# Gated attention and feed-forward block: the last block's second layer in two column parts

### What does this kernel compute?

```python
x = x + tanh(g_xattn[0]) * attention(layernorm(x), ctx, ctx)    # x, ctx: 16 x 512 x 512, 16 heads, |i - j| <= 128
x = x + tanh(g_ffn[0]) * ffn(layernorm(x))

def ffn(x):                                                      # w1: 2048 x 512, w2: 512 x 2048
    h = relu(einsum('bsd,hd->bsh', x, w1) + b1)
    hq = float_quantize(h, 4, 3)                                 # fp8
    wq = float_quantize(w2, 4, 3)                                # fp8
    bq = float_quantize(b2, 5, 10)                               # fp16
    out = einsum('bsh,dh->bsd', hq, wq) + bq
    return float_quantize(out, 5, 10)                            # fp16
```

### Which lines change?

The columns of the last block's second layer are split at 352. All 16 matmuls for columns 0 to 351 run first, into the `f_bank` that this block used before; then 16 for columns 352 to 511, into `s_bank[0]`, which attention no longer uses. VectorE runs its two operations for each part, and each part is stored on its own. The last block's matmuls are issued in one go where its first slot was; VectorE's second operation follows the first directly, where it was one slot later. The other seven blocks are as they were.

```diff
+LAST_SPLIT = 352
...
+        LAST_PARTS = ((slice(0, LAST_SPLIT), f_bank[HALF * HALVES % 2]), (slice(LAST_SPLIT, D), s_bank[0]))
...
-                for n in range(BLOCKS):
+                for n in range(BLOCKS - 1):
                     if t == ffn2_done_at(n) + 2:
                         sp.wait_ge(y_done, n + 1)
                         sp.dma_start(out_rows[n], y[:, n % HALF, :]).then_inc(stored[n % HALF], 16)
-            for q in stored:
-                sp.wait_ge(q, 16 * HALVES)
+            for i, (cols, _) in enumerate(LAST_PARTS):
+                sp.wait_ge(y_done, BLOCKS + i)
+                sp.dma_start(out_rows[BLOCKS - 1][:, cols], y[:, (BLOCKS - 1) % HALF, cols]).then_inc(stored[HALF - 1], 16)
+            for i in range(HALF):
+                sp.wait_ge(stored[i], 16 * (HALVES + (1 if i == HALF - 1 else 0)))
...
+                if t == ffn2_done_at(BLOCKS - 1) + 1:
+                    n = BLOCKS - 1
+                    for i, (cols, bank_of_part) in enumerate(LAST_PARTS):
+                        dve.wait_ge(ffn2_done, n + 1 + i)
+                        if i == 0:
+                            dve.wait_ge(y_done, n - HALF + 1)
+                        nc.vector.tensor_tensor(y16[:, n % HALF, cols], bank_of_part[:, cols], b2_q[:, cols],
+                                                ALU.add).then_inc(y16_done, 1)
+                        dve.wait_ge(y16_done, n + 1 + i)
+                        if i == 0:
+                            dve.wait_ge(stored[n % HALF], 16 * (n // HALF))
+                        nc.vector.scalar_tensor_tensor(out=y[:, n % HALF, cols], in0=y16[:, n % HALF, cols], scalar=tg[:, 1:2],
+                                                       in1=x1_of(n)[:, cols], op0=ALU.mult, op1=ALU.add).then_inc(y_done, 1)
...
+                    if HALF * s + tb == BLOCKS - 1:
+                        if part == 0 and n == 0:
+                            last_block()
+                        return
...
+            def last_block():
+
+                for cols, bank_of_part in LAST_PARTS:
+                    for f in range(FT):
+                        last = nc.tensor.matmul(bank_of_part[:, cols], hq[:, f, (HALVES - 1) % 2, P:2 * P], w2_q[:, f, cols],
+                                                start=(f == 0), stop=(f == FT - 1))
+                    last.then_inc(ffn2_done, 1)
```

### What does the profiler show before the change?

The page is one execution under the profiler, slowest core; times in us unless marked ns, Lnnn a source line. Parts: engine busy times, 40 slices in busy tenths (PEclk is TensorE's granted clock), DMA queues, the critical chain, the costliest instruction groups (busy, mean ns, idle before and its releaser), DMA issues.

```text
span 244.3 us, 6745 instructions; the slowest of 8 cores (240.8 to 244.3 us)
## 1 busy us (share of the span) xinstructions
PE 225.1 (92%) x2576; PEld 170.2 (70%) x2576; DVE 148.4 (61%) x461; ACT 156.6 (64%) x428; POOL 89.6 (37%) x143
## 2 busy tenths in 40 slices
PE   6959599988877999999999999999999999999993
PEld 6915365756566888787567888875788886588851
DVE  3397647788785767687998695569756403800022
ACT  3394656767679877987867889888688631033310
POOL 7221855666838855683512221213221110000000
PEclk9977869999999999999999999999999999999999
DMA  4687574652764566336113300000110000110002
GB/s 129 177 154 178 127 188 116 192 157 88 219 208 121 159 169 165 86 96 185 27 43 92 77 11 3 0 3 0 46 47 1 3 0 3 43 43 3 0 3 86
DMA packets 12192, 21.03 MB, mean 86 GB/s; under 512 B 2240, under 2 KB 2240, under 8 KB 12160
## 3 DMA queue, kind: packets, MB, share of 16 engines
q1 hardware_dynamic: 12160, 20.59, 31.2%
HBM read 13.38 MB, written 2.10 MB: 63 GB/s over the span
## 4 chain that ended last, share of the span: by engine, by line
PE 79%; DVE 7%; ACT 7%; issue 3%; SPq 2%; DMA 1%; POOL 0%; ACTq 0%; DVEq 0%; POOLq 0%
PE f_bank L886 32%; PE f_bank L901 10%; PE o_bank L1007 8%; PE t_bank L940 7%; PE s_bank L982 6%; PE f_bank L908 3%; PE t_bank L1020 3%; PE m_bank L865 3%; PE m_bank L841 2%; ACT probs_t L579 2%; DVE masked L739 2%; PE f_bank L948 2%; ACT masked L590 1%; SPq L406 1%; SPq L396 1%
## 5 line engine op out<-in xcount | busy, mean ns | idle before, releaser
L739 DVE CUSTOM_DVE_ANT_0 masked<-s_bank,mask 128x256 f32<-128x256 f32 (+1 forms) x128 | 61.7, 488 | 28.8 <-PE s_bank L982 26.3
L579 ACT ACTIVATE probs_t<-t_bank 128x256 f32<-128x256 f32 (+1 forms) x128 | 54.8, 435 | 5.8 <-PE t_bank L940 5.3
L556 ACT ACTIVATE hq<-f_bank,b_sb 128x256 fp8e4<-128x256 f32 x64 | 30.4, 474 | 37.4 <-PE f_bank L886 37.3
L476 POOL TENSOR_SCALAR_AFFINE_SELECT probs_t<-probs_t 128x512 f32<-128x512 f32 x48 | 31.1, 663 | 63.1 <-ACT probs_t L579 62.9
L982 PE MATMUL s_bank<-keys,queries 96*128 96x256 f16 (+1 forms) x128 | 40.2, 314 | 6.2 <-DVE nmax L739 2.1
L940 PE MATMUL t_bank<-queries,keys 128*128 128x128 f16 x320 | 39.8, 223 | 5.3 <-ACT queries L583 3.8
L590 ACT ACTIVATE masked<-masked,nbias 128x256 f32<-128x256 f32 (+1 forms) x80 | 44.3, 553 | 0.2 <-DVE nbias L739 0.2
L940 PEld LDWEIGHTS t_bank<-queries,keys 128*128 128x128 f16 x320 | 24.4, 99 | 22.7 <-ACT probs_t L579 11.0
L886 PE MATMUL f_bank<-xt_hi,w_hi 128*128 128x256 f16 x256 | 38.4, 272 | 0.1
L886 PE MATMUL f_bank<-xt_hi,w_lo 128*128 128x256 f16 x256 | 38.4, 272 | 0.0
L886 PE MATMUL f_bank<-xt_lo,w_hi 128*128 128x256 f16 x256 | 38.4, 272 | 0.0
(11 more groups left out here) (101 smaller groups left out, 294.0 us busy)
## 6 DMA issues: line engine op xcount, KB each, us to landing
w_raw<-in_L_ffn_w SPq DMA_DIRECT2D x16, 256.0 KB, 3.2
y<-in_L_ffn_w SPq DMA_DIRECT2D x16, 256.0 KB, 3.0
x<-in_x SPq DMA_DIRECT2D x8, 256.0 KB, 4.3
ctx_sb<-in_ctx SPq DMA_DIRECT2D x8, 256.0 KB, 4.5
out_y<-y SPq DMA_DIRECT2D x8, 256.0 KB, 2.0
queries<-packed_q SPq DMA_DIRECT2D x14, 128.0 KB, 2.5
keys<-packed_k SPq DMA_DIRECT2D x12, 128.0 KB, 2.6
queries<-packed_q SPq DMA_DIRECT2D x14, 64.0 KB, 2.4
```

Of the source, the lines that this page charges most:

```text
L476: nc.gpsimd.affine_select(out=corner, in_=corner, compare_op=ALU.is_ge, fill=0.0, base=0, pattern=[[0, GRP], [-1 if before else 1, P]], ch ...
L556: nc.scalar.activation(hq[:, f, s % 2, :], f_bank[(f + 1) % 2][:, 0:HALF * P], ACT.Relu, bias=b1_sb[:, f:f + 1], saturate=False).then_inc( ...
L579: nc.scalar.activation(probs_t[:, u % PROBS, h % GRP, 0:width * P], tile[:, 0:width * P], ACT.Exp, scale=SCALE).then_inc(expt_done, 1)
L739: nc.vector.tensor_tensor_reduce(masked[:, m % 3, 0:width * P], tile[:, 0:width * P], mask[:, col:col + width * P], scale, BIG, ALU.add, A ...
```

### What were the times without the change?

| | us |
|---|---|
| median of 3 runs | 245.55 (243.82 to 245.6) |
| the profiled execution, span | 244.3 (the slowest of 8 cores, 240.8 to 244.3) |
| TensorE matmul busy | 225.1 (92%) |
| VectorE busy | 148.4 (61%) |
| ScalarE busy | 156.6 (64%) |
| GpSimd busy | 89.6 (37%) |
| store of one block (256 KB), issue to landing | 2.0 |
| granted TensorE clock, slowest core | 0.971 of full |

### What was predicted before the run?

The prediction took a single-file chain to bound the kernel's end: TensorE's last matmuls, VectorE's two operations, the store. Savings of 0.65 us (y) and 0.35 us (store) sum to 1.0 us off 245.55 us: 244.5 us, range 243.2 to 245.8.

### What happened to the run time?

The edit hardly moved the run time (-0.42%).

The change took the median from 245.55 us to 244.19 us, in 22 runs of each. The ratio is 0.9958, with a 95% interval of 0.9938 to 0.9978: 0.42% faster, or 1.03 us by the ratio on 245.55 us, with an interval of 0.5 to 1.5 us; the medians themselves lie 1.36 us apart. Medians here count every execution, while ratios leave out the few that any kernel runs in a slower state, such as the one of 276.8 us among the 22 of before. The profiled execution has a span of 242.8 us on its slowest core, where before had 244.3 us.

What follows compares the result with a forecast made beforehand.

Steps and rivals of the forecast that it cites:

- narrower matmuls cost at most 0.1 us: Last block on TensorE: 16 matmuls of 352 and 16 of 160 columns end no more than 0.1 us later.
- The rival of the forecast: Last block's matmuls: weight loads of 98 ns don't hide behind 160 columns, costing 0.5 us; no chance of its own given.
- 150 ns plus 1.05 ns a column: VectorE's time for an operation: a fixed 150 ns plus about 1.05 ns a column, from 256 and 512 columns.
- The forecast for y: End of VectorE's sums: part two costs 0.32 and 0.38 us, so y is complete 0.65 us sooner, near 241.15 us.
- 0.35 us less for 80 KB in rows of 640 bytes: Last store: 80 KB, not 256 KB, saves up to 0.45 us at 400 GB/s, counted as 0.35 us for short rows.
- The rival, that the second store queues behind the first: Last store: queues and moves short rows slowly, 1 us more than counted; no chance of its own given.

### Why was the prediction right?

**The main cause.** Behind the kernel's last matmul nothing ran but VectorE's two operations on 512 columns and one store of 256 KB, one after the other. With the last block in parts of 352 and 160 columns, part one's addition and gated sum ran under part two's matmuls, and y was complete 7.73 us after the start of the last two blocks' second layer instead of 8.42 us: 0.69 us. The last store carried 80 KB instead of 256 KB, and the rest behind y fell from 2.51 us to 2.13 us: 0.38 us. Together these are 1.07 us by the medians of the eight cores, and the measured time fell by 1.03 us (ratio 0.9958, interval 0.9938 to 0.9978).

**That it is the overlap.** With the matmuls whole again, and sums and stores still in two parts, the kernel took 245.72 us against 245.89 us of the kernel before (ratio 0.9999), and the stretch from the start of the last two blocks' second layer to the end of the span was 10.89 us against 10.93 us: y came 0.32 us later, and the smaller last store gave 0.36 us back. Splitting only the matmuls gave 10.97 us. Neither the split matmuls alone nor the split sums and stores alone shorten the kernel by more than 0.04 us; together they gave 9.86 us.

**TensorE.** The forecast was that narrower matmuls cost at most 0.1 us, since a weight load still hides behind 160 columns. With only the matmuls split, the last block took 3.51 us where a whole one takes 3.45 us. The rival of the forecast, that loads which don't hide behind 160 columns cost 0.5 us, did not happen.

**VectorE.** The forecast took 150 ns plus 1.05 ns a column, from the additions of 256 and 512 columns, and expected 0.52 us for 352 and 0.32 us for 160; they took 524 and 325 ns. For the gated sums it took 0.58 and 0.38 us, and they took 0.58 and 0.39 us. The Trainium skill, VectorE: DVE Perf Modes, section "The TRN2 errata — SBUF-src ops pay a fixed extra latency per instruction", gives (N + 151) / 0.96 ns for an fp32 addition of N columns; the trace agrees with it to about 1 ns at both widths, although the input here is fp32 in PSUM and the output fp16. The forecast for y was 0.65 us sooner, and it came 0.69 us sooner. Of this difference 0.02 us is that part two's addition started at 239.95 us, before part one's gated sum had ended at 239.99 us, so that it added 0.30 us to the chain and not 0.32; the rest is of the size of the forecast's roundings.

**The store.** The forecast was 0.35 us less for 80 KB in rows of 640 bytes, and it was 0.38 us in the change. That size is right in part by luck. It was 0.45 us at 400 GB/s less 0.10 us allowed for short rows, and the runs show no sign of such a cost: with a last store of 128 KB in rows of 1 KB the rest behind y fell from 2.51 to 2.23 us, and with 80 KB to 2.13 us, which is 2.2 ns a KB for the first step and 2.1 ns for the second. What was too high was the saving at 400 GB/s, which would be 2.6 ns a KB. With both parts' sums but one store of 256 KB, the kernel took 245.12 us and the stretch was 10.22 us, 0.36 us more than the change's. The rival, that the second store queues behind the first, did not happen: it was issued 0.7 us behind the first, while that was still under way, and landed in 1.6 us. The store of 128 KB, issued 1.75 us behind its first, took 1.7 us; an 80 KB store with no other near it was not run. The Trainium skill, DMA: Bandwidth & Descriptors, section "🔬 Anatomy of one DMA — SWDGE (gpsimd) path", puts a fixed 2.0 us on a transfer and the bytes at 436 GB/s on top, for descriptors that software makes. These stores, on a hardware queue, took 2.0 us for 256 KB and 1.6 us for 80 KB. The slope, 180,224 bytes in 0.4 us or about 450 GB/s, is near the page's, though times given to 0.1 us leave it between 360 and 600 GB/s. The fixed part is an estimate of about 1.4 us (2.0 us less 262,144 bytes at 450 GB/s). It lies below the page's 2.0 us, which with 256 KB would make 2.6 us; for these stores the measurement decides.

**The size.** The forecast was 244.5 us, 1.0 us off; the median was 244.19 us, with 1.03 us by the ratio of the runs. That 1.03 comes so near to 1.0 is partly luck, as its interval is 0.5 to 1.5 us; the firmer figure is the 1.07 us inside the cores. That the median lies 0.3 us lower than forecast is within the scatter of the runs, which is set before the change acts: in the profiles of the two kernels the cores entered the last second layer anywhere between 229.80 and 233.39 us.

### What carries over to other kernels?

At the end of a kernel, count what stands behind the last matmul, and give the last tile to the next engine in parts, so that all but a small remainder runs under TensorE. Cut unevenly: part two's matmuls should last as long as VectorE's work on part one. The cut at 352 matched them within 0.07 us, while an equal cut at 256 left VectorE waiting 0.8 us for TensorE and gave back 0.29 us of the 1.07: y came 0.19 us later, and the larger last store cost 0.10 us. No other cut was run. Splitting the sums and the store behind matmuls that are still whole added 0.32 us to the path by the sums and took 0.36 us off by the store, so it changed next to nothing. A gain of 1 us in 245 is best read inside a core, between a fixed point of the program and its end, where the cores of one run lay within 0.3 us of each other.

### What did the runs show of the hardware?

Matmuls of 160 columns, each with its own load of 128 x 128 fp8 weights, ran at about 70 ns each: 3.51 us for 32 matmuls, less 2.40 us for the 16 of 352 columns, is 1.11 us for 16. Their weight loads are listed at 98 ns each in the change's groups by shape, longer than the matmuls' own distance (count, busy us, mean ns, idle before):

```profile
L933 PEld LDWEIGHTS s_bank<-w_q,hq 128*128 128x128 fp8e4 x16 | 1.2, 98 | 0.1
```

Still the whole block in 32 matmuls was only about 0.05 us longer than in 16 of 512 columns, so the loads all but hide.

Two operations of VectorE with no wait between them overlap a little: in the change the addition of 160 columns, listed with 0.33 us, began 0.04 us before the gated sum ahead of it had ended. With the last block's matmuls left whole and only the sums and stores in parts, its input had long been there; it began 0.08 us before, and advanced the chain by 0.25 us instead of 0.30 us. So in the change part two's matmuls held it up by some 0.05 us at most, an estimate from these two starts.

In every run in which part one's sums overlapped with part two's matmuls, they read one bank of PSUM while TensorE wrote another; sums that overlap with matmuls in one bank were not tried. The Trainium skill, PSUM — Partial Sum Buffer, section "PSUM bank collisions raise a hardware error ⚠️", says that VectorE reading a bank which TensorE is writing raises an error, even at other columns. No run here shows it.
